# Attention inside a one-core transformer block: the next unit's half-0 scores move between value chunks 4-5 and 6-7

## The edit

In half 0 the value matmuls of chunks 4 and 5 (twelve of the half's 24 are those of chunks 4 to 7; six of them move) are issued after MX and ahead of the next unit's ST, and chunks 6 and 7 follow ST. Half 1 is as it was. No instruction is added or removed. The waits for the second half of E and El (`jc == 4`) now stand ahead of ST, too.

```
                         early = p == 0
                         if early and not (last and k >= 6):
                             max_scores(n + 2, k + 2, p, head)
+                        if early:
+                            values(n, k, p, range(4, 6))
                         if not (last and k == 7):
                             scores(n + 1, k + 1, p)
...
                             max_scores(n + 2, k + 2, p, head)
-                        values(n, k, p, range(4, KC))
+                        values(n, k, p, range(6 if early else 4, KC))
```

## The program it belongs to

```
for each of 8 batches, 8 heads, 1024 tokens, head size 32:
    q, k, v = conv1x1(inp), conv3x3(inp), conv3x3(inp)      # rotary turn on q and k
    dots = q @ k.T * SCALE                                  # 1024 x 1024 per head
    attn = softmax(dots)
    attn = einsum('bhij,hg->bgij', attn, mix)               # heads mixed after the softmax
    out  = einsum('bhij,bhjd->bhid', attn, v)
x = x + gate(conv1x1(out))
x = x + mixture_of_8_experts_top2(layernorm(x))             # two layers of size 512, gelu
```

## Baseline

| | |
|---|---|
| median of three runs | 2832.96 us (2831.38 to 2837.14) |
| the profiled execution | 2832.34 us, span 2830.6 us |
| TensorE matmul busy | 2723.4 us, 96% of the span |
| VectorE busy | 2278.7 us, 81% |
| ScalarE busy | 1634.9 us, 58% |
| GpSimd busy | 1280.2 us, 45% |
| chain that ended last | PE 72%, POOL 8%, DVE 8%, issue 6%, ACT 5% |
| lines of that chain | PE PV 47%, PE ST 12%, PE MX 12% |

### One profiled run, no edit

One profiled execution on the slowest core, in us unless ns is written; L12 is line 12 of the kernel. 1 busy time (PEld: TensorE's weight loads), 2 busy tenths in 40 slices (PEclk: granted clock), 3 DMA queues, 4 the chain that ended last, 5 costly groups with the idle time before them and its releaser, 6 DMA issues.

```text
span 2830.6 us, 50941 instructions
## 1 busy us (share of the span) xinstructions
PE 2723.4 (96%) x19690; PEld 2553.9 (90%) x19690; DVE 2278.7 (81%) x3720; ACT 1634.9 (58%) x2650; POOL 1280.2 (45%) x985
## 2 busy tenths in 40 slices
PE   6999999999999999999999999999999999999995
PEld 5899989998999899998999899989999899988785
DVE  6788788878878888878888898888887888868563
ACT  3566546654666456654666366645666366667670
POOL 4144523544246514643355514651454325547883
PEclk9999999999999999999999999999999999999998
DMA  2645030102102021202111220202110201147785
GB/s 100 221 183 221 24 109 23 32 26 97 38 26 73 35 74 39 64 23 97 49 30 58 79 57 24 74 23 87 24 40 18 98 25 39 59 127 241 240 265 199
DMA packets 96342, 238.04 MB, mean 84 GB/s; under 512 B 19704, under 2 KB 24386, under 8 KB 96102
## 3 DMA queue, kind: packets, MB, share of 16 engines
q1 hardware_dynamic: 87014, 217.84, 23.4%
q0 software_dynamic: 9088, 16.94, 1.7%
HBM read 131.23 MB, written 105.30 MB: 84 GB/s over the span
## 4 chain that ended last, share of the span: by engine, by line
PE 72%; POOL 8%; DVE 8%; issue 6%; ACT 5%; DMA 1%; SPq 0%; POOLq 0%; DVEq 0%; ACTq 0%
PE PV L754 47%; PE ST L754 12%; PE MX L754 12%; POOL yrows L712 4%; POOL acc L640 1%; ACT qst L1211 1%; DVE E L1565 1%; ACT xr L1211 1%; ACT Eh L1211 1%; ACT E L1211 1%; DVE mcol L1600 1%; DVE E L1566 1%; DVE rt L1570 1%; POOL rows L665 1%; POOL rt L633 1%
## 5 line engine op out<-in xcount | busy, mean ns | idle before, releaser
L640 POOL TENSOR_TENSOR acc<-acc,tmp 128x256 f32<-128x256 f32 x448 | 706.3, 1577 | 1276.0 <-DVE tmp L1623 1274.0
L1211 ACT ACTIVATE Eh<-ST 128x1024 fp32r<-128x1024 f32 x512 | 525.3, 1026 | 673.4 <-PE ST L754 673.4
L754 PE MATMUL PV<-vh,Eh 128*128 128x258 f32 x4096 | 753.7, 286 | 0.0
L754 PE MATMUL PV<-vh,El 128*128 128x258 f32 x4096 | 745.7, 284 | 0.0
L754 PE MATMUL PV<-vl,Eh 128*128 128x256 f32 x4096 | 737.6, 281 | 4.4 <-DVE vl L1595 4.4
L1600 DVE TENSOR_REDUCE mcol<-MX 128x1 f32<-128x1024 f32 x512 | 624.8, 1220 | 122.7 <-PE MX L754 113.5
L754 PEld LDWEIGHTS PV<-vh,Eh 128*128 128x128 f32 x4096 | 615.9, 189 | 29.0 <-issue 6.7
L1609 DVE TENSOR_TENSOR El<-E,Eh 128x1024 fp32r<-128x1024 f32 x512 | 638.4, 1247 | 0.0
L754 PEld LDWEIGHTS PV<-vl,Eh 128*128 128x128 f32 x4096 | 600.2, 189 | 6.1 <-DVE vl L1595 6.1
L754 PEld LDWEIGHTS PV<-vh,El 128*128 128x128 f32 x4096 | 597.0, 189 | 0.2
L1211 ACT ACTIVATE E<-ST 128x1024 f32<-128x1024 f32 x512 | 522.0, 1020 | 0.0
(11 more groups left out here) (268 smaller groups left out, 3284.7 us busy)
## 6 DMA issues: line engine op xcount, KB each, us to landing
rows<-xr SPq DMA_DIRECT2D x68, 520.0 KB, 6.3
stk<-rt SPq DMA_DIRECT2D x64, 512.0 KB, 2.8
kst<-stk SPq DMA_DIRECT2D x192, 128.0 KB, 2.6
qst<-stk SPq DMA_DIRECT2D x192, 128.0 KB, 3.0
wt<-wall SPq DMA_DIRECT2D x39, 514.0 KB
wt<-wall SPq DMA_DIRECT2D x39, 512.5 KB, 4.9
xrow<-rows SPq DMA_DIRECT2D x39, 260.0 KB, 3.6
xr<-in_x_dram SPq DMA_DIRECT2D x8, 512.0 KB, 3.6
```

The costliest lines, as they stand in the source:

```text
L640: nc.gpsimd.tensor_tensor(acc[:, ic, :], acc[:, ic, :], tmp[:, p, :], ALU.add).then_inc(s_acc, 1)
L754: return nc.tensor.matmul(o, w, m, start=start, stop=stop)
L1211: return nc.scalar.activation(o, i, func, **kw)
```

## Measured

Slower: a run takes 0.62% more time than it did.

The changed kernel took 2849.59 us (2848.73 to 2853.94), against 2832.96 us before: ratio 1.0062, 95% interval 1.0051 to 1.0073, so 16.6 us slower. Lines of its page: the span, the engines' busy time, and the engines' shares of the chain that ended last.

A forecast was written before the change was run, and what follows sets the result against it. The prediction took TensorE to bound the attention, its work back to back. A gain of 18 us against stalls of 18 and 10 us gave +10 us, likely 2843 us, with a range of 2821 to 2862 us.

The forecast's parts named there:

- the moved matmuls fill a wait of the scores: ST of half 0 waits for the maxima's row, 28 times, 20.2 us; six value matmuls (0.72 us) cover most: gain 18 us.
- the later scores make the layer norm late, and this holds up the maxima's matmuls: Last head pair: ST 0.72 us later delays El and layer norm; MX of half 1 stalls 0.65 us, 28 times: 18 us.
- El of half 1 is needed too early: Chunk 4 uses El about 1.1 us earlier; stalls behind routing pieces, first two head pairs: 1.5 us a batch, 10 us.
- The forecast slack of 0.1 us in a plain unit: Between El of half 1 and its chunk 4 use, 1.2 us shrinks to about 0.1 us; plain units should just hold.
- The sum: Whole kernel: -18 + 18 + 10 = +10 us, likely 2843 us; chance of slower 0.57.
- The way to the other side: Layer norm and routing stalls half as large (14 us), full 20 us gain: 2827 us, or about 2820 without routing stalls; faster 0.25.

## Afterwards

### Why the prediction was right about the direction, and which sizes it missed

The main cause: the change made TensorE wait for VectorE in two new places, and these two costs, about 20 us and about 22 us, together outweigh a real gain of about 28 us. Kernel before 2833.0 us, changed kernel 2849.6 us. In names: TensorE makes the scores ST and, for the row maxima, MX; ScalarE makes the exponentials Eh, VectorE their rounding rest El; a unit is a head times a quarter of the queries, and eight units are a head pair. With only the layer norm's passes put ahead of El on VectorE the changed kernel took 2829.8 us (19.8 less). With only the six matmuls ahead of ST exchanged, so that they use Eh alone and all of El's matmuls for chunks 4 to 7 follow ST, it took 2827.4 us (22.2 less); with both it took 2805.7 us. The terms are nearly additive: -27.8 + 20 + 22 = +14, measured +16.6.

- **That the moved matmuls fill a wait of the scores.** Right in its mechanism, too small in size: 18 us were forecast and 27.8 us measured, once both costs were out of the way. The forecast took the idle time of TensorE's matmuls, 20.2 us in 28 places, as the whole loss. The weight loads showed 42.8 us of idle time in 55 places for the same cause: the matmul list leaves out the part of a wait that passes under the matmul ahead of it, and the shortest waits as a whole. But 42.8 us was not the price either: 37.7 us of it went, for 27.8 us of time. In one unit of the second head pair the spacing fell by 0.72 us (8.86 to 8.14 us), the whole time of the six matmuls. By the spacing of the units in the kernel before and in the one with both costs away, about 24 us lie in units with this wait; for the rest, some 0.03 us in each of many other units, the runs show no cause.
- **That the later scores make the layer norm late, and this holds up the maxima's matmuls.** Right, in place and in size: 28 waits of 0.65 us, 18 us, were forecast. The changed kernel's trace has 28 such waits of the weight loads, 19.3 us or 0.69 us each, and putting the layer norm ahead of El brought 19.8 us. The same move on the kernel before brought nothing (2833.4 against 2833.0 us), so there was no such stall before the change.
- **That El of half 1 is needed too early.** Right in its mechanism, too small in size: 10 us were forecast and 22.2 us measured. The forecast looked for these stalls only behind the routing pieces of the first two head pairs, at 1.5 us a batch, and let the other units hold. The trace has 60 such waits, 22.6 us: 14.6 us in the first two head pairs, about 2.0 us in each batch with routing, and 7.9 us in the third and the last, which the forecast put at nothing. The forecast slack of 0.1 us in a plain unit left nothing for any other small work on VectorE, nor for an El that takes longer. In seven of the 60 waits, the longest at 0.9 us each, El took 1.77 us and not 1.22: it had begun inside an addition on GpSimd. The forecast did not count that.
- **The sum.** 10 us slower was forecast, 16.6 us measured. Both missed terms, 10 us of gain and 12 us of cost, nearly cancelled each other, so by luck the forecast time was closer than its terms were.
- **The way to the other side: stalls half as large as forecast, 14 us, would make the change faster, at 2820 to 2827 us.** (Its lower end counts no routing stalls; with 9 us for the layer norm and the full gain of 20 us that gives 2822 us.) The stalls came to about 42 us and not to 14. But with the two stalls taken away, by other matmuls ahead of the scores and another order on VectorE, six matmuls ahead of the scores made the kernel 1% faster than before.

### What to carry to other kernels

Work moved ahead of a late matmul hides that matmul's wait, and makes everything late that hangs on the matmul's result; so follow the result through the next engines to the point where the first engine waits for them again, and compare with the slack there. Also look at the operands of the work that moves: choose the part of it whose operands have been ready for long (here Eh, not El). For a pipelined engine read a wait from the weight loads as well as from the matmuls, and take neither as the price. Here the scores' wait read 20.8 us from matmuls and 42.8 us from weight loads, and taking most of it away was worth 27.8 us; the wait for El read 8.6 and 22.6 us, and was worth 22.2 us. And look for a wait in every unit that has side work, not in one kind alone.

### What was not expected of the hardware

GpSimd's addition `acc` took 1577 ns on average before and 1179 ns after (706.3 to 528.4 us in all), though nothing in it was changed. Single ones, with El on VectorE beside it, of the kernel before and of the kernel after:

```profile
1217.02 1.22 DVE L1609 TENSOR_TENSOR El<-E,Eh 128x1024 fp32r<-128x1024 f32 x1
...
1217.18 1.65 POOL L640 TENSOR_TENSOR acc<-acc,tmp 128x256 f32<-128x256 f32 x1 [2.20 <-DVE tmp L1623]
```

```profile
1218.94 0.73 POOL L640 TENSOR_TENSOR acc<-acc,tmp 128x256 f32<-128x256 f32 x1 [2.04 <-DVE tmp L1625]
```

Before, the addition began while El ran (1217.02 to 1218.24) and ended 0.59 us after it. After the change VectorE was idle for 0.56 us there, the addition took 0.73 us, and it was El, begun at 1219.43 before the addition's end at 1219.67, that took 1.32 us and not 1.22. The Trainium skill, page "SBUF — State Buffer", section "SBUF: two separate sides", says that a VectorE instruction with two SBUF inputs and a GpSimd instruction that reads SBUF lock each other out, the first to start holding the ports; these rows agree.

The same meeting of the two engines stands at the longest waits for El. Rows of the kernel after, second head pair:

```profile
1416.10 0.77 POOL L640 TENSOR_TENSOR acc<-acc,tmp 128x256 f32<-128x256 f32 x1 [3.44 <-DVE tmp L1625]
1416.19 1.77 DVE L1611 TENSOR_TENSOR El<-E,Eh 128x1024 fp32r<-128x1024 f32 x1
...
1418.01 0.30 PEld L754 LDWEIGHTS PV<-vh,El 128*128 128x128 f32 x2 [0.90 <-DVE El L1611]
```

El began 0.09 us behind the addition, took 1.77 us and ended 1.09 us after the addition did; the value matmuls waited 0.90 us for it. In the kernel before, this El took as long (1.76 us), but there the scores stood ahead of its first use, and no wait of this kind is listed. By these rows some 0.55 us of each of the seven longest waits, about 4 us in all, go with the addition. That is an estimate; no run moved the addition, so what it costs the kernel's time is not shown. GpSimd is busy 40% of the span.
